# Row maxima of the attention scores from bf16 parts in four 32-column strips, one head each

### What does this kernel compute?

```python
# x: (2, 1024, 512), 32 heads of 16; all float32
q, k, v = split(x @ w_attn.T, 3); q, k = rope(q), rope(k)
attn = softmax(where(causal, q @ k.T / sqrt(16), -inf))
y = attn @ v + gating * softmax(q @ ak.T / sqrt(512)) @ av   # ak, av: 10 adapter rows
x = layernorm(x + y @ w_proj.T)
# feed-forward: base linear, plus low-rank A (64) and top-2 of 16 experts B
x = layernorm(x + x @ base_w.T + base_b + 0.5 * delta(x, A, B, router_w))
```

### What does the change do?

The max tiles are computed from `qst` and `kst`, the bf16 parts, as four matmuls of 32 columns each, one head each, instead of one of 128 columns. `qbd`, `khr`, `hmask` and what builds them are removed; `kst` has three buffers instead of two, and the memory plan is laid out anew. Two memsets of the values and the setting of the constant rows of `kst` move on GpSimd. The first keys are loaded right behind their own store. The lists of steps are changed: all max tiles of the first groups now stand behind the ropes and most of the values, and in the groups scores go in pairs.

```diff
-QBD_BUFS = 3
+KST_BUFS = 3
...
 FIRST_STEPS = [
-    ("v", 0), ("v'", 0), ("v", 1), ("v'", 1), ("v", 2), ("v'", 2), ("m", 0), ("m", 1), ("v", 3), ("v'", 3), ("m", 2), ("m", 3), ("ak", 0),
-    ("v", 4), ("v'", 4), ("m", 4), ("m", 5), ("kt", 0), ("av", 0), ("v", 5), ("m", 6), ("m", 7), ("v'", 5), ("as", 0), ("as", 1), ("v", 6),
-    ("m", 8), ("m", 9), ("v'", 6), ("m", 10), ("m", 11), ("v", 7), ("m", 12), ("m", 13), ("v'", 7), ("m", 14), ("tr", 0), ("m", 15),
+    ("v", 0), ("v'", 0), ("v", 1), ("v'", 1), ("v", 2), ("v'", 2), ("v", 3), ("v'", 3), ("ak", 0), ("v", 4), ("v'", 4), ("v", 5), ("v'", 5),
+    ("av", 0), ("kt", 0), ("m", 0), ("m", 1), ("v", 6), ("m", 2), ("m", 3), ("as", 0), ("as", 1), ("v'", 6), ("m", 4), ("m", 5), ("v", 7),
+    ("m", 6), ("m", 7), ("v'", 7), ("m", 8), ("m", 9), ("m", 10), ("m", 11), ("m", 12), ("tr", 0), ("m", 13), ("m", 14), ("m", 15),
-AMID_ROPES = [("m", 0), ("m", 1), ("m", 2), ("m", 3), ("ak", 0), ("m", 4), ("m", 5)]
...
 GROUP_STEPS = [
-    ("s", 0), ("m", 0), ("s", 1), ("m", 1), ("s", 2), ("pv", 0), ("m", 2), ("s", 3), ("pv", 1), ("tr", 0), ("yt", 0), ("s", 4), ("m", 3),
-    ("pv", 2), ("s", 5), ("m", 4), ("pv", 3), ("s", 6), ("m", 5), ("pv", 4), ("s", 7), ("m", 6), ("pv", 5), ("s", 8), ("m", 7), ("pv", 6),
-    ("s", 9), ("m", 8), ("pv", 7),
+    ("s", 0), ("s", 1), ("m", 0), ("pv", 0), ("m", 1), ("s", 2), ("s", 3), ("pv", 1), ("m", 2), ("pv", 2), ("tr", 0), ("yt", 0), ("s", 4), ("s", 5),
+    ("m", 3), ("pv", 3), ("m", 4), ("s", 6), ("pv", 4), ("m", 5), ("pv", 5), ("s", 7), ("s", 8), ("m", 6), ("pv", 6), ("m", 7), ("pv", 7),
+    ("s", 9), ("m", 8),
...
-        khr = sb("khr", [P, NT, T], F32R)
-        kst = [sb(f"kst{i}", [P, TH, T], BF16) for i in range(2)]
+        kst = [sb(f"kst{i}", [P, TH, T], BF16) for i in range(KST_BUFS)]
-        qbd = [sb(f"qbd{i}", [P, KB, HG, QB], F32R) for i in range(QBD_BUFS)]
...
             def load_keys(a):
-                    sp.dma_start(kst[a % 2][i:KR:len(TERMS)].rearrange("d (c h) t -> d c (h t)", h=HG), by_row(k_parts_d[a, n])).then_inc(S(f"kst{a}_ld"), 16)
+                    sp.dma_start(kst[a % KST_BUFS][i:KR:len(TERMS)].rearrange("d (c h) t -> d c (h t)", h=HG), by_row(k_parts_d[a, n])).then_inc(S(f"kst{a}_ld"), 16)
             def load_weight(n):
             store_parts(0)
+            load_keys(0)
...
-            load_keys(0)
+            load_keys(1)
...
-            load_keys(1)
+            load_keys(2)
...
-                if g in (1, 3):
-                    sp.wait_ge(S("score_full"), NSC * (g + 1))
-                    load_keys(g // 2 + 2)
+                if g == 1:
+                    sp.wait_ge(S("score_full"), NSC * 2)
+                    load_keys(3)
-                    sp.wait_ge(S("max_full"), NMB * NG)
+                    sp.wait_ge(S("score_full"), NSC * 4)
...
-            gp.memset(vb[:, 1:KB, :, HD:HD + 1], 1.0).then_inc(S("v_set"), 1)
-            gp.memset(vb[:, 0:KB, :, HD + 1:VW], 0.0).then_inc(S("v_set"), 1)
             def add_turn(u):
-            def spread_queries(g):
-                if g >= QBD_BUFS:
-                    gp.wait_ge(S("max_full"), NMB * (g - QBD_BUFS + 1))
-                a, h = g // 2, HG * (g % 2)
-                gp.tensor_tensor(qbd[g % QBD_BUFS][:], qr[:, a].rearrange("p (j q) -> p j q", q=QB).unsqueeze(2).to_broadcast([P, KB, HG, QB]),
-                                 hmask[:, h:h + HG].unsqueeze(1).unsqueeze(3).to_broadcast([P, KB, HG, QB]),
-                                 ALU.mult).then_inc(S("qbd_built"), 1)
             def mask(g, kb):
...
+            gp.memset(vb[:, 1:KB, :, HD:HD + 1], 1.0).then_inc(S("v_set"), 1)
+            gp.memset(vb[:, 0:KB, :, HD + 1:VW], 0.0).then_inc(S("v_set"), 1)
+            gp.wait_ge(S("xq_low"), 1)
+            gp.wait_ge(S("v_set"), 2)
+            set_ones(0)
+            gp.wait_ge(S("ones0_set"), 1)
-            gp.wait_ge(S("roped"), QUERIES + 1)
-            gp.wait_ge(S("hmask_ld"), 16)
-            spread_queries(0)
-            spread_queries(1)
-            gp.wait_ge(S("qbd_built"), 2)
+            gp.wait_ge(S("part_low"), UNITS)
-            set_ones(0)
-            gp.wait_ge(S("ones0_set"), 1)
-            gp.wait_ge(S("part_low"), UNITS)
-            spread_queries(2)
+            set_ones(1)
+            gp.wait_ge(S("ones1_set"), 1)
-            gp.wait_ge(S("qbd_built"), 3)
-            set_ones(1)
-            gp.wait_ge(S("ones1_set"), 1)
+            set_ones(2)
+            gp.wait_ge(S("ones2_set"), 1)
             for g in range(NG):
-                if g + QBD_BUFS < NG:
-                    spread_queries(g + QBD_BUFS)
...
             def high_part(u):
-                if u != QUERIES:
-                    act.copy(khr[:, KEYS.index(u)], turn[u % 3][:]).then_inc(S("key_high"), 1)
             def mid_part(u):
...
-                    ve.wait_ge(S("key_high"), u - 2)
...
+            turn_unit(4)
+            spread_adapter_keys()
+            rest_part(3)
+            rest_part(4)
-            read_max(0)
-            read_max(1)
-            turn_unit(4)
-            read_max(2)
-            read_max(3)
-            rest_part(3)
-            spread_adapter_keys()
-            read_max(4)
-            read_max(5)
-            rest_part(4)
-                if (what, n) in AMID_ROPES:
-                    continue
...
             def max_scores(n):
-                if w == 0:
-                    pe.wait_ge(S("qbd_built"), g + 1)
-                    pe.wait_ge(S("key_high"), a + 1)
+                if n == 0:
+                    pe.wait_ge(S("qst_ld"), 16 * len(TERMS))
+                if w == 0 and g % 2 == 0:
+                    pe.wait_ge(S(f"kst{a}_ld"), 16 * len(TERMS))
...
-                    last = pe.matmul(out[:, col:col + nk * P], qbd[g % QBD_BUFS][:, qb].rearrange("p h q -> p (h q)"),
-                                     khr[:, a, P * k0:P * (k0 + nk)], start=True, stop=True)
+                    for hh in range(HG):
+                        h = HG * (g % 2) + hh
+                        last = pe.matmul(out[QB * hh:QB * (hh + 1), col:col + nk * P], qst[0:KR, h, a, QB * qb:QB * (qb + 1)],
+                                         kst[a % KST_BUFS][0:KR, h, P * k0:P * (k0 + nk)], start=True, stop=True)
...
-                        pe.wait_ge(S("qst_ld"), 16 * len(TERMS))
-                    if g % 2 == 0:
-                        pe.wait_ge(S(f"kst{a}_ld"), 16 * len(TERMS))
-                    if g in (0, 2):
+                    if g in (0, 2, 4):
...
-                        last = pe.matmul(out[:, col:col + WIDTH[kb]], kst[a % 2][0:KX, h, P * kb:P * (kb + 1)],
+                        last = pe.matmul(out[:, col:col + WIDTH[kb]], kst[a % KST_BUFS][0:KX, h, P * kb:P * (kb + 1)],
```

More of the change, by code:

```diff
@@ L153 @@
 K1 = 1024
-KEPT = plan(8 * K1, ("khr", 16 * K1), ("qst", 16 * K1), ("vb", 32 * K1), ("kst1", 16 * K1), ("qr", 4 * K1),
-            ("y_all", 4 * K1), ("qbd0", 4 * K1), ("qbd1", 4 * K1), ("qbd2", 4 * K1))
+KEPT = plan(8 * K1, ("kst0", 16 * K1), ("qst", 16 * K1), ("vb", 32 * K1), ("kst2", 16 * K1), ("qr", 4 * K1),
+            ("y_all", 4 * K1), ("yth", 4 * K1), ("ytl", 4 * K1), ("swap1", 4 * K1))
 plan(KEPT, ("xh", 16 * K1), ("xl", 16 * K1), ("xqh", 4 * K1), ("xql", 4 * K1), ("wqh", 8 * K1), ("wql", 8 * K1),
@@ L158 @@
      ("parts0", 6 * K1), ("ath", 1280), ("atl", 1280), ("akbd", 1280))
-PLAN["turn1"], PLAN["swap1"] = PLAN["y_all"], PLAN["qbd2"]
+PLAN["turn1"] = PLAN["y_all"]
 plan(PLAN["xqh"], ("turn2", 4 * K1), ("swap2", 4 * K1))
 plan(PLAN["wqh"], ("parts1", 6 * K1), ("parts2", 6 * K1))
-plan(PLAN["kst1"], ("wvh", 8 * K1), ("wvl", 8 * K1))
+plan(PLAN["kst2"], ("wvh", 8 * K1), ("wvl", 8 * K1))
 plan(KEPT, ("pt0", 18 * K1), ("pt1", 18 * K1), ("yts0", K1), ("yts1", K1), ("ynew0", 512), ("ynew1", 512))
 PLAN["wph"], PLAN["wpl"] = PLAN["wqh"], PLAN["wql"]
-PLAN["kst0"] = PLAN["wkh"]
+PLAN["kst1"] = PLAN["wkh"]
 plan(PLAN["cs"], ("asb0", 1280), ("asb1", 1280), ("pa0", 1280), ("pa1", 1280), ("avbd", 2 * K1), ("pat0", 2 * K1), ("pat1", 2 * K1))
@@ L168 @@
 plan(PLAN["cs"], ("wfh", 8 * K1), ("wfl", 8 * K1), ("ar", 1280), ("bias", 2 * K1), ("xin0", 2 * K1))
-plan(PLAN["khr"], ("wbh0", 8 * K1), ("wbl0", 8 * K1))
-plan(PLAN["kst0"], ("wbh1", 8 * K1), ("wbl1", 8 * K1))
+plan(PLAN["kst1"], ("wbh0", 8 * K1), ("wbl0", 8 * K1))
+plan(PLAN["kst2"], ("wbh1", 8 * K1), ("wbl1", 8 * K1))
 plan(PLAN["pt0"], ("xth0", 2 * K1), ("xth1", 2 * K1),
@@ L175 @@
      ("out0", 2 * K1), ("out1", 2 * K1), ("xt0", 2 * K1), ("xt1", 2 * K1))
-PLAN["yth"], PLAN["ytl"] = PLAN["qbd0"], PLAN["qbd1"]
 WEIGHTS = ["w_projT", "base_wT", "B_T", "B_T"]
@@ L209, in build @@
         ident, identb = tiny("ident", [P, P]), tiny("identb", [P, P], BF16)
-        cmask, vkeep, hmask = tiny("cmask", [P, BANK]), tiny("vkeep", [P, 1]), tiny("hmask", [P, TH])
+        cmask, vkeep = tiny("cmask", [P, BANK]), tiny("vkeep", [P, 1])
```

(2 more changed lines are left out.)

### Where does the old version spend its time?

The page is one execution under the profiler, slowest core; times in us unless marked ns, Lnnn a source line. Parts: engine busy times, 40 slices in busy tenths (PEclk is TensorE's granted clock), DMA queues, the critical chain, the costliest instruction groups (busy, mean ns, idle before and its releaser), DMA issues.

```text
span 201.4 us, 3853 instructions; the slowest of 8 cores (199.6 to 201.4 us)
## 1 busy us (share of the span) xinstructions
PE 181.2 (90%) x1478; PEld 130.8 (65%) x1478; DVE 147.7 (73%) x359; ACT 96.7 (48%) x174; POOL 105.3 (52%) x125
## 2 busy tenths in 40 slices
PE   7899999897699986699999999999998995999960
PEld 7788898675376863387455555556555785888850
DVE  0265699999999688976989899898406259834384
ACT  3478246423606411447575858585898242050200
POOL 8445045379977877403467676837332482164400
PEclk9999999999789999559999999999999998599998
DMA  4999920040449998970029605920571000000011
GB/s 94 308 282 353 271 77 3 0 156 0 158 156 218 241 279 245 241 239 0 3 78 234 215 3 127 228 97 3 150 268 57 2 3 2 0 0 0 3 52 54
DMA packets 11507, 24.68 MB, mean 123 GB/s; under 512 B 2768, under 2 KB 2976, under 8 KB 10400
## 3 DMA queue, kind: packets, MB, share of 16 engines
q1 hardware_dynamic: 11488, 24.43, 42.2%
HBM read 19.97 MB, written 4.46 MB: 121 GB/s over the span
## 4 chain that ended last, share of the span: by engine, by line
PE 61%; DVE 27%; issue 4%; ACT 3%; DMA 3%; SPq 0%; POOL 0%; DVEq 0%
PE ps L278 10%; PE ps L1083 9%; PE ps L280 9%; PE ps L279 9%; PE ps L1133 8%; PE ps L1118 8%; DVE ps L768 4%; DVE swap L711 3%; DMA x_raw<-in_xT 3%; DVE swap L709 3%; DVE wvl L823 2%; DVE swap L716 2%; DVE turn L708 2%; DVE qst L800 2%; DVE mx L770 2%
## 5 line engine op out<-in xcount | busy, mean ns | idle before, releaser
L637 ACT ACTIVATE pt<-ps 128x480 f32<-128x480 f32 (+1 forms) x80 | 43.7, 559 | 23.5 <-PE ps L1118 23.1
L1083 PE MATMUL ps<-khr,qbd 128*128 128x512 f32 (+2 forms) x96 | 35.3, 420 | 5.4 <-DVE mx L768 2.2
L424 POOL TENSOR_SCALAR_AFFINE_SELECT pt<-pt 128x128 f32<-128x128 f32 x64 | 18.0, 308 | 36.3 <-ACT pt L637 36.3
L768 DVE CUSTOM_DVE_ANT_0 ps<-ps,cmask 128x128 f32<-128x128 f32 (+3 forms) x64 | 30.4, 509 | 3.4 <-PE ps L1083 3.0
L1118 PE MATMUL ps<-qst,kst 112*128 112x224 bf16 (+7 forms) x256 | 30.8, 234 | 0.0
L1133 PE MATMUL ps<-pt,vb 128*32 128x32 f32 (+7 forms) x512 | 28.0, 297 | 1.1 <-ACT yts L612 0.6
L770 DVE TENSOR_REDUCE mx<-ps 128x1 f32<-128x512 f32 x32 | 21.8, 687 | 4.9 <-PE ps L1083 4.7
L1083 PEld LDWEIGHTS ps<-khr,qbd 128*128 128x128 f32 x96 | 17.1, 200 | 11.9 <-DVE mx L768 5.6
L1118 PEld LDWEIGHTS ps<-qst,kst 112*128 112x128 bf16 x256 | 15.7, 100 | 11.0 <-ACT pt L637 4.1
L1133 PEld LDWEIGHTS ps<-pt,vb 128*32 128x32 f32 x512 | 10.4, 108 | 13.0 <-issue 8.1
L409 POOL TENSOR_TENSOR turn<-turn,swap 128x1024 f32<-128x1024 f32 x4 | 10.7, 2684 | 10.9 <-DVE swap L711 10.9
(11 more groups left out here) (167 smaller groups left out, 389.4 us busy)
## 6 DMA issues: line engine op xcount, KB each, us to landing
kst<-k_parts_d SPq DMA_DIRECT2D x24, 256.0 KB, 6.1
k_parts_d<-parts SPq DMA_DIRECT2D x4, 768.0 KB, 7.9
x_raw<-in_xT SPq DMA_DIRECT2D x8, 256.0 KB, 7.3
wbl_raw<-in_B_T SPq DMA_DIRECT2D x2, 1024.0 KB, 9.4
qst<-q_parts_d SPq DMA_DIRECT2D x6, 256.0 KB, 5.1
wk_raw<-in_wkT SPq DMA_DIRECT2D x4, 256.0 KB, 6.8
wq_raw<-in_wqT SPq DMA_DIRECT2D x1, 1024.0 KB, 11.2
cs<-in_cs SPq DMA_DIRECT2D x1, 1024.0 KB, 13.0
```

Of the source, the lines that this page charges most:

```text
L424: gp.affine_select(out=blk, in_=blk, compare_op=ALU.is_ge, fill=0.0, base=SHARE - 1, pattern=[[0, HG], [SHARE, QB]], channel_multiplier=-1 ...
L637: act.activation(dst, src, ACT.Exp, scale=float(HD) ** -0.5).then_inc(S("exp_done"), 1)
L768: last = ve.tensor_tensor_reduce(blk, blk, cmask[:, BANK - nk * P:], 1.0, NEG, ALU.add, ALU.max, m[:, 0, qb:qb + 1])
L1083: last = pe.matmul(out[:, col:col + nk * P], qbd[g % QBD_BUFS][:, qb].rearrange("p h q -> p (h q)"), khr[:, a, P * k0:P * (k0 + nk)], star ...
```

### How long did it take before?

| what | value |
|---|---|
| time, median of 3 runs (lowest to highest) | 205.44 us (205.18 to 205.45) |
| the profiled execution's own time, and its span | 203.13 us, 201.4 us |
| TensorE matmul busy | 181.2 us (90%), 1478 instructions |
| VectorE busy | 147.7 us (73%) |
| ScalarE busy | 96.7 us (48%) |
| GpSimd busy | 105.3 us (52%) |
| chain of waits, shares | PE 61%, DVE 27%, issue 4%, ACT 3%, DMA 3% |
| max tile matmuls (L1083), 96 of them | 35.3 us busy |
| reading of maxima (L768 and L770), 64 and 32 | 30.4 and 21.8 us busy |
| spreading of queries (L416), 8 | 16.1 us busy |

### What was predicted before the run?

It took TensorE and VectorE as both nearly full in the steady attention groups, with VectorE limiting the gain. 205.44 - 3 (groups) - 1 (opening) = 201.4 us, with some clock loss 202.0 us, range 197.0 to 207.5.

### What happened to the run time?

Run time went up by 6.0%.

The changed kernel takes 217.78 us (215.73 to 218.79, 4 runs) where the kernel before takes 205.44 us in the same series: 1.060 times as long, 95% interval 1.055 to 1.065. Some executions of any kernel run in a slower state, in which the cores of a die show a lower clock; every ratio here leaves them out, so it can differ a little from the quotient of the two medians. The profiled execution took 215.73 us, its slowest core spans 214.0 us (the cores 208.1 to 214.0).

The account below looks back on a forecast made before the run.

Parts of the forecast that it names:

- strips run side by side: Max tiles in the groups: four concurrent 32-column strips take 0.3 us a tile instead of 0.4, some 0.8 us a group.
- VectorE stops the gain: Steady groups: VectorE's unchanged reading of maxima limits the gain to about 0.5 us a group over 5.5 groups, 3 us.
- GpSimd's spreading: Opening: this 1.89 us work, now removed, ran as VectorE's product stretched to 2.90 us against 1.51 for its like.
- queries back from DRAM: Opening: no maximum can start until queries and keys return, about 61 us; six tiles, 4.2 us of reading, move behind the ropes.
- TensorE fills the wait with values: Opening: while queries and keys travel through DRAM, TensorE has the values to compute; no separate size given.
- the first scores at 79 us: End of the opening: first scores start at 79 us instead of 80.26, counted as 1 us less.
- The prediction's own worst case: Opening: strips' 384 matmuls and late start idle VectorE near 60 to 67 us; scores 4 us later, 209 us; slower: 0.26.
- some loss to later clock dips: Whole kernel: an allowance for later clock falls, moving the forecast from 201.4 to 202 us.

### Why was the prediction wrong?

The main cause of the outcome is the opening: the first max tile now waits until the bf16 queries have been to DRAM and back, and the first scores start about 9 us later. With that late start alone put into the kernel before, it took 214.13 us instead of 205.42, 8.7 of the 12.3 us. With the f32r max tiles of the first two groups and the old opening order put back into the changed kernel, it took 204.12 us, 13.7 us less than the change as made. The second cause is TensorE's clock: after a fall to half, narrow strips kept it there for 24 to 27 us on five of eight cores, worth 5 to 6 us, which the gain in the later groups (3.4 us on core 0) does not pay for. On core 0 the parts add up so: 6.7 us in the opening, 2.3 us in the first group, which the late start alone costs too (2.4 us, with half clock for 13.7 us on all eight cores instead of 7 to 10), 5.6 us in the second group, which the late start alone does not cost (0.1 us), and 3.4 us won back, 11.2 in all.

Step by step:

- The prediction said that strips run side by side and make a full tile cheaper, 0.3 us instead of 0.4: right, and better than said, as the work behind it starts 0.22 us after it. The Trainium skill, "TensorE: Matmul & The Clock Gate", Part 3 (packing small matmuls), says that column tiles of a 32-column width run concurrently, with a gain of 2.38 for three of them; the trace agrees, four strips of 512 columns showing 0.40 us together.
- It said that VectorE stops the gain at about 0.5 us a group, 3 us in all: about right in size, but not shown to come from the strips. The period went from 9.37 to 8.62 us, and 3.4 us were won on core 0 behind group 2 (0.9 us on the slowest core, which lost the rest to the pause named below); VectorE is then busy 9.45 of 10 us. The sum gave all of it to the strips and nothing to taking scores in pairs. On another, slower chip (granted clock 0.81), full-width bf16 tiles with paired scores had a period of 9.56 us and strips with single scores 9.74 us, though a full-width tile holds TensorE about 0.1 us longer there (0.36 against 0.26 us), so, if a bf16 tile of full width costs what the f32r one did, the pairs bring at least as much as the strips. The agreement of the sizes is in part luck. The period of before was also read off two rows taken for a reading of maxima (106.96 and 116.34 us); they are VectorE's spreading of the rows into `qst`, and the 9.4 us stand all the same.
- It said that GpSimd's spreading is what stretches VectorE's product to 2.90 us, so that the opening gains without it. The stretch stays: the same product takes 3.00 us and the next one 3.04, with GpSimd's subtraction for the low bf16 parts beside both (from 45.58 and 52.16 us, 2.1 us each). Something is gained, as GpSimd has less to do: the queries' last part was ready at 54.34 us, against 55.49 before, and on all cores 0.5 to 2.7 us sooner.
- It had the queries back from DRAM at about 61 us: this is the step that failed. They are back at 68.6 us. The store began at 54.34 and took 3.59 us; the six loads took 3.8 us to issue, since one costs about 0.58 us and a gap; and the last landed 7.51 us after its issue. Nearly the same times were in the trace of before, where the loads were issued from 59.06 us and the queries were back at 68.2 to 70.0 us on the eight cores, but nobody waited for them there. No row gives 61 us: in the trace of before the last of the six loads was only sent at 62.3 us. Holding back the next load until the queries had landed did not bring them forward (first tile at 66.8 to 69.0 us against 66.4 to 68.7).
- It said that TensorE fills the wait with values: it ran out of such work at 61.5 us and stood for 7.2 us.
- It had the first scores at 79 us: they came at 89.0 us. VectorE read its first maximum at 69.34 us instead of 51.05 and then had all 18 tiles in a row. The prediction's own worst case named just this (the first scores 4 us later, 209 us) but with half its size, and counted on no loss of clock.
- It put "some loss to later clock dips" at about half a microsecond: two groups cost 7.9 us more on core 0. On the slowest core the clock fell at 86 us; from 80 to 90 us TensorE worked 6.05 of 10 us there, because VectorE's reading set the pace. The clock then stayed at half until 110 us, though TensorE was busy all the time from 100 to 110. In the kernel before it had been down for 7 to 10 us. With full-width bf16 tiles in place of the strips, in the kernel whose opening was put back and on a slower chip (granted clock 0.81 in the groups), it came back in 7 to 10 us on all eight cores, and the second group took 10.8 to 11.7 us; with strips it took 15.2 to 16.6 us on five to seven cores of eight, with paired scores and with single ones. That slowest core also lost 2.8 us to a pause of TensorE at 132.19 us and a short fall of the clock behind it, which the prediction did not have and which the runs do not explain.

What stays open: why strips keep the clock low. The runs show that they do, not what the chip counts, nor whether it is the width of the products or their number, four for one. How the 0.75 us a group at the full clock divide between strips and pairs was not measured on the chip that gave them.

### What carries over to other kernels?

Before a product is fed from data that goes through DRAM, read in the trace when that data lands, not when it is sent, and count the readers behind it that must then run in a row. Time saved in the steady groups is small beside a hole in the opening: here 3.4 us against 6.7 us, and against another 7.9 us when the hole and the slow reading let the clock fall. And on all cores it is the worst core that counts: with products of ones added to hold the clock, two cores of eight got it back within 4 us and ended 10 to 11 us before the slowest one, and the kernel still took 216.07 us.

### What was not expected of the hardware?

- Narrow products and the clock. With 128-column tiles half clock in the first groups ended after 7 to 14 us on all 24 cores of three kernels (before, late start alone, full-width bf16 tiles). With 32-column strips, which let TensorE look just as busy (10.00 of 10 us), it lasted 20 to 27 us on 16 of the 24 cores of three others (the changed kernel, and the one with its opening put back, with paired and with single scores).
- 100 products of ones before the first max tile and 73 between the later ones kept the granted clock up to 90 us on six cores, but it fell all the same when they ended, and six cores then stayed at half clock for 17 us or so.
- One chip granted 0.81 in the groups of the two executions profiled on it, and the kernel before took 215.72 us there instead of 205.42. The Trainium skill, "TensorE: Matmul & The Clock Gate", Part 1, describes a limit at 13/16 of 2.4 GHz for a whole die, reached once a third core of it runs dense matmuls. The 0.81 of these windows agrees with it; on the first chip, where all eight cores were at work too, the groups of the changed kernel and of the one before read 1.00 on all cores between 108 and 118 or 115 and 125 us, so the limit did not hold there.
- Two VectorE products of 1,024 columns took 3.00 and 3.04 us with GpSimd's subtraction beside them, as one took 2.90 us beside the spreading; in the trace of before a like product took 1.51 us.
- TensorE paused for 0.8 to 1.1 us near 130 us on two of eight cores of the changed kernel, on the first of them between two strips of one tile, where the kernel has no wait, and for 0.4 to 1.4 us on five of eight cores of the same kernel with the keys' load held back. None of the other six kernels shows such a pause between 105 and 160 us on any core. What causes it is not known.
